# Softmax denominators by way of DRAM, two pairs of output buffers, and another order of the maximum jobs in a decoder layer

## What was changed

The sums of the first three groups are taken out of the output buffers by DMA, 32 rows of 128 (`den_c`), inverted there, stored in DRAM and read back, each head's to 32 partitions (`den_sb`); GpSimd multiplies and adds. The buffers of outputs are two pairs (`YS`), one for each parity of the group. The sums of the last group are turned by TensorE, inverted and widened by VectorE, and spread by TensorE; VectorE multiplies and adds, in the program of the next batch's entry. In a step the first two maximum jobs stand between the two pairs of scores, and only the values and further jobs behind the second pair. The copy of the causal output stands in step 5 of a group instead of step 9.

```diff
@@ -50,6 +50,7 @@
     b_rows = nc.dram_tensor("b_rows", (NS, T), F32).ap()
     rows_in = nc.dram_tensor("rows_in", (ROWS, RW), F32).ap()
     picked_rows = nc.dram_tensor("picked_rows", (NOWHERE, DM), F32).ap()
+    dens = nc.dram_tensor("dens", (2, HG, T), F32).ap()
     kept_res = nc.dram_tensor("kept_res", (NB, T, DM), F32).ap()
     kept_abel = nc.dram_tensor("kept_abel", (NB, T, DM), F32).ap()
     kept_sel = nc.dram_tensor("kept_sel", (NB, NE, T), F32).ap()
@@ -125,6 +126,9 @@
         mparts = sb("mparts", [HG * TT, 2, 3, P], BF16)
         den_sb = xn[:].rearrange("p (a t) n -> p a (t n)", a=2)
         mrest = sb("mrest", [HG * TT, P])
+        den_c = sb("den_c", [2 * HG * TT, P])
+        den_t = sb("den_t", [P, 2 * TT * HG])
+        den_wide = xn[:].rearrange("p (i a) n -> p i (a n)", i=2)
 
         m8 = sb("m8", [P, TT, 8])
         sel = sb("sel", [P, TT, NE])
@@ -291,12 +295,12 @@
             bc3_ready dt_mm abs_done sp_ready cn_mm gen_in pow_mm pow_ev b_src_ready b_stored b_ready a_done
             h_done g_done y_mm y_read u_ready outproj_mm masked qkv_mm high_ready rest_ready bp_mm bp_ready mid_ready parts_ready v_mm
             v_init v_ready ones_ready max_mm max_done mt_mm mt_read mparts_ready ring_mm ring_read pv_mm
-            pv_copied norm_ready y_ready wp_mm res_added hid_mm hid_ready eo_mm ab_mm abel_pre abel_ready
+            pv_copied y_ready wp_mm res_added hid_mm hid_ready eo_mm ab_mm abel_pre abel_ready
             sel_d sel_e sel_ready wT_mm wT_ready moeT_mm moeT_ready rot_mm noted gate_z gate_e out_ready
             stored dve_chain1 fxn_ready fxT_mm fxT_ready res_read fchain kept rows_told weighed route_ready
             mask_ready rank_mm rest_back tables numbered bias_mm bias_read ab_ready eb2_mm eb2_ready sel_back rows_mm
             rowsT_ready eo_ready summed diffed act_chain1 dve_chain2 dve_chain3 pool_chain4
-            den_ready""".split()
+            den_ready dens_out dens_kept dens_in turned_mm""".split()
         NWB, NXB, NEB, NIB, NPK, NAB = 3, 4, 3, 6, 4, 3
         S = {n: sem(n) for n in names}
         parts_stored = [sem(f"parts_stored{i}") for i in range(NPT)]
@@ -355,7 +359,7 @@
         assert used[0] == YT_AT
         YT = [ar(T) for _ in range(NG)]
         yt_end = used[0]
-        Y1, Y2, R1, R2 = ar(T), ar(T), ar(T), ar(T)
+        YS = [(ar(T), ar(T)) for _ in range(2)]
         assert used[0] <= pre_at
         ar_start(scan_at + NS * T + DT * (3 * T + 4))
         ab = ar(TT * (DM + NE)).rearrange("p (t n) -> p t n", t=TT)
@@ -756,10 +760,7 @@
         JOBS = KJOBS + HG * TT
 
         def ring(g, k, h):
-            return HG * (STEPS * g + k) + h + 2 * max(g - 1, 0) + (2 if g >= 1 and k >= 2 else 0)
-
-        def ring_den(g, i):
-            return HG * STEPS * (g + 1) + 2 * g + i + (2 * HG if g + 1 < NG else 0)
+            return HG * (STEPS * g + k) + h
 
         def scatter(pool, k):
             t, j = k // TOPK, k % TOPK
@@ -827,6 +828,22 @@
                         experts_gpsimd(pool)
 
             def tensor(pe):
+                def turned_sums():
+                    pe.wait_ge(S["pv_copied"], 2 * NG)
+                    for i, y in enumerate(YS[(NG - 1) % 2]):
+                        for t in range(TT):
+                            last = mm(bank(5)[:, (i * TT + t) * HG:(i * TT + t + 1) * HG], y[:, tok(t)],
+                                      den_sel[:, 0:P:32], i + t == 0, i + t == TT)
+                    last.then_inc(S["turned_mm"], 1)
+
+                def spread_sums():
+                    pe.wait_ge(S["den_ready"], NG)
+                    for i in range(2):
+                        for t in range(TT):
+                            last = mm(bank(6 + i)[:, tok(t)], den_wide[:, i, tok(t)],
+                                      ident[:], True, True)
+                    last.then_inc(S["turned_mm"], 1)
+
                 def project():
                     pe.wait_ge(S["y_ready"], NG)
                     for t in range(TT):
@@ -889,7 +906,11 @@
                     pe.wait_ge(S["eb2_ready"], 2)
                     pe.wait_ge(S["sel_back"], 16)
 
+                if ends:
+                    pe.wait_ge(S["ring_read"], HG * STEPS * NG)
+                    turned_sums()
                 if not begins:
+                    spread_sums()
                     project()
                     bias_rows()
                     bias(range(8))
@@ -898,9 +919,9 @@
                     pe.wait_ge(load_w, 16 * len(FIRST))
                 if begins:
                     to_columns(pe, xnE, TT * ends, 0)
+                    if ends:
+                        spread_sums()
                     pe.wait_ge(S["xT_ready"], 2 + 2 * ends)
-                    if ends:
-                        pe.wait_ge(S["ring_read"], ring_den(NG - 1, 1) + 1)
                     for m in range(2 * DT):
                         if ends and m == DT:
                             project()
@@ -1147,15 +1168,32 @@
                         nc.vector.tensor_tensor(u[:, m, :], delta[:, m, :], xs[:, m, :], ALU.mult)\
                             .then_inc(S["u_ready"], 1)
 
+                def last_sums():
+                    dve.wait_ge(S["turned_mm"], 1)
+                    fed(nc.vector.reciprocal(den_t[:], bank(5)[:, 0:2 * TT * HG]))
+                    dve.wait_ge(S["y_ready"], NG - 1)
+                    nc.vector.tensor_copy(den_wide.rearrange("p i (c n) -> p (i c) n", n=32),
+                                          den_t[:].unsqueeze(2).to_broadcast([P, 2 * TT * HG, 32]))\
+                        .then_inc(S["den_ready"], 1)
+
+                def last_heads():
+                    dve.wait_ge(S["turned_mm"], 2)
+                    y = YS[(NG - 1) % 2]
+                    fed(nc.vector.tensor_tensor(y[0], y[0], bank(6), ALU.mult))
+                    fed(nc.vector.tensor_tensor(y[1], y[1], bank(7), ALU.mult))
+                    nc.vector.tensor_tensor(YT[NG - 1], y[0], y[1], ALU.add).then_inc(S["y_ready"], 1)
+
                 if begins:
                     dve.wait_ge(x_loaded, 16 * (b + 1))
                     normalise(dve, link, x_sb, xnE)
+                if ends:
+                    last_sums()
+                if begins:
                     dve.wait_ge(S["xT_mm"], 2 + 2 * ends)
                     nc.vector.tensor_copy(xT[:, 1, :], bank(1)).then_inc(S["xT_ready"], 1)
                     link(nc.vector.memset(xp[:, :, 0:3], 0.0))
                 if ends:
-                    dve.wait_ge(S["den_ready"], NG)
-                    nc.vector.reciprocal(R2, R1).then_inc(S["norm_ready"], 1)
+                    last_heads()
                 if begins:
                     conv(0)
                     conv(1)
@@ -1469,12 +1507,24 @@
                     load_heads(2, x)
                 load_max_rows(1, CAUSAL)
                 load_max_rows(1, CONTEXT)
-                sp.wait_ge(S["pv_mm"], STEPS)
-                for x in range(4):
-                    load_heads(3, x)
-                for g in range(2, NG):
-                    for side in range(2):
-                        load_max_rows(g, side)
+                for g in range(NG - 1):
+                    sp.wait_ge(S["pv_copied"], 2 * (g + 1))
+                    for i, y in enumerate(YS[g % 2]):
+                        sp.dma_start(den_c[i * HG * TT:(i + 1) * HG * TT, :], y[HD:P:32, :])\
+                            .then_inc(S["dens_out"], 16)
+                    if g == 0:
+                        for x in range(4):
+                            load_heads(3, x)
+                    sp.wait_ge(S["den_ready"], g + 1)
+                    sp.dma_start(dens.rearrange("i h (q p) -> (i h q) p", p=P), den_c[:]).then_inc(S["dens_kept"], 16)
+                    sp.wait_ge(S["dens_kept"], 16 * (g + 1))
+                    sp.wait_ge(S["y_ready"], g)
+                    for i in range(2):
+                        sp.dma_start(den_sb[:, i, :], dens[i].unsqueeze(1).to_broadcast([HG, 32, T]))\
+                            .then_inc(S["dens_in"], 16)
+                    if g + 2 < NG:
+                        load_max_rows(g + 2, CAUSAL)
+                        load_max_rows(g + 2, CONTEXT)
 
             def gpsimd(pool):
                 nc.gpsimd.memset(VC[:, :, :, HD + 1:VW], 0.0)
@@ -1518,22 +1568,14 @@
                 all_stored(pool)
                 ones_rows(2)
                 pool.wait_ge(S["ones_ready"], 2 * NPAR)
-                for g in range(NG):
-                    if g + 1 < NG:
-                        masks(g + 1, 0)
-                        masks(g + 1, 1)
-                    pool.wait_ge(S["ring_read"], ring_den(g, 1) + 1)
-                    nc.gpsimd.tensor_tensor(R1, den_sb[:, 0, :], den_sb[:, 1, :], ALU.mult)\
-                        .then_inc(S["den_ready"], 1)
-                    if g + 1 < NG:
-                        masks(g + 1, 2)
-                    nc.gpsimd.tensor_tensor(Y1, Y1, den_sb[:, 1, :], ALU.mult)
-                    if g + 1 < NG:
```

(55 more changed lines are left out.)

## What the kernel has to compute

```python
x = x + mamba(layernorm(x))
q, k, v = heads(xn @ Wq + bq), heads(xn @ Wk + bk), heads(xn @ Wv + bv)
att = where(causal, q @ k.T * scale, -inf)
y = softmax(att) @ v
attc = heads(xn @ Wcq + bcq) @ heads(ctx @ Wck + bck).T * scale
y = y + softmax(attc) @ heads(ctx @ Wcv + bcv)
x = x + y @ Wp + bp
x = x + experts(layernorm(x))
```

## The kernel as it stood

| what | value |
|---|---|
| median of 3 runs | 1931.47 us (1931.35 to 1934.1) |
| the profiled execution's own time | 1937.27 us |
| its span | 1935.5 us |
| mean granted TensorE clock | 0.917 |
| PE busy | 1519.7 us (79%) |
| DVE busy | 1356.8 us (70%) |
| ACT busy | 852.4 us (44%) |
| POOL busy | 716.3 us (37%) |

### One profiled run, no edit

The page is one execution under the profiler, slowest core; times in us unless marked ns, Lnnn a source line. Parts: engine busy times, 40 slices in busy tenths (PEclk is TensorE's granted clock), DMA queues, the critical chain, the costliest instruction groups (busy, mean ns, idle before and its releaser), DMA issues. The chain is left out here.

```text
span 1935.5 us, 19324 instructions
## 1 busy us (share of the span) xinstructions
PE 1519.7 (79%) x6456; PEld 726.0 (38%) x6456; DVE 1356.8 (70%) x2009; ACT 852.4 (44%) x1618; POOL 716.3 (37%) x678
## 2 busy tenths in 40 slices
PE   5697789883987798884977888845677998669995
PEld 2354322231554222142544222322232221458874
DVE  5998587658995777479995876579977684434334
ACT  3543346654543356644433466544333567212211
POOL 2564332322864412226653322227644222222221
PEclk9799889996999799987999799978998899779998
DMA  4930441003002530012004420021014300247754
GB/s 134 341 105 24 112 91 42 1 1 118 20 1 70 137 62 1 1 51 85 3 1 120 107 42 2 1 88 45 1 40 125 73 10 1 66 129 247 239 171 132
DMA packets 123843, 147.17 MB, mean 76 GB/s; under 512 B 18725, under 2 KB 106542, under 8 KB 121696
## 3 DMA queue, kind: packets, MB, share of 16 engines
q1 hardware_dynamic: 120000, 137.27, 24.4%
q0 software_dynamic: 3744, 8.66, 1.2%
HBM read 96.53 MB, written 50.79 MB: 76 GB/s over the span
## 5 line engine op out<-in xcount | busy, mean ns | idle before, releaser
L166 PE MATMUL PS<-arena 128*32 128x512 f32 (+10 forms) x4150 | 862.8, 451 | 117.6 <-ACT arena L1778 30.1
L166 PEld LDWEIGHTS PS<-arena 128*32 128x32 f32 (+3 forms) x4150 | 363.9, 128 | 598.3 <-ACT arena L1778 269.7
L1778 ACT ACTIVATE arena<-PS 128x512 f32<-128x512 f32 (+3 forms) x768 | 375.3, 541 | 271.0 <-PE PS L166 269.1
L1353 POOL TENSOR_TENSOR arena<-arena 128x1024 f32<-128x1024 f32 x128 | 305.1, 2385 | 239.1 <-DVE arena L1379 139.8
L1809 DVE TENSOR_REDUCE maxs<-PS 128x1 f32<-128x1024 f32 x256 | 301.3, 1216 | 53.6 <-PE PS L166 53.3
L1379 DVE TENSOR_TENSOR_SCAN arena<-PS,arena 128x1024 f32<-128x1024 f32 x128 | 292.1, 2282 | 6.1 <-ACT PS L1328 6.1
L1328 ACT ACTIVATE PS<-arena,A_neg 128x511 f32<-128x511 f32 x256 | 165.9, 681 | 240.3 <-DVE arena L1379 191.0
L166 PE MATMUL PS<-arena,ident 128*128 128x512 f32 (+1 forms) x560 | 259.8, 590 | 5.4 <-DVE arena L1388 5.4
L1498 POOL TENSOR_SCALAR_AFFINE_SELECT arena<-arena 128x128 f32<-128x128 f32 x256 | 73.7, 300 | 324.4 <-ACT arena L1778 320.4
L1388 DVE TENSOR_TENSOR arena<-arena,PS 128x1024 f32<-128x1024 f32 x128 | 156.2, 1220 | 6.9 <-PE PS L166 2.8
L1813 DVE TENSOR_REDUCE maxs<-PS 128x1 f32<-128x512 f32 (+3 forms) x256 | 107.9, 481 | 62.8 <-PE PS L166 62.0
(11 more groups left out here) (260 smaller groups left out, 1632.1 us busy)
## 6 DMA issues: line engine op xcount, KB each, us to landing
arena<-in_ew SPq DMA_DIRECT2D x46, 512.0 KB, 4.6
arena<-stack_parts SPq DMA_DIRECT2D x288, 64.0 KB, 2.2
rows_in<-nil SPq DMA_DIRECT2D x16, 1088.0 KB, 12.5
arena<-b_rows SPq DMA_DIRECT2D x16, 1024.0 KB, 7.6
stack_parts<-arena SPq DMA_DIRECT2D x40, 384.0 KB, 2.5
arena<-stack_parts SPq DMA_DIRECT2D x96, 128.0 KB, 4.1
arena<-rows_in SPq DMA_DIRECT2D x23, 272.0 KB, 5.0
arena<-picked_rows SPq DMA_DIRECT2D x16, 256.0 KB, 3.5
```

The source lines that it names most:

```text
L166: return nc.tensor.matmul(o, l, r, start=start, stop=stop)
L1353: nc.gpsimd.tensor_tensor(b_sb[i % 2], u[:, 2 * kh:2 * kh + 2, :], Brow[:, n, :].unsqueeze(1).to_broadcast([P, 2, T]), ALU.mult).then_inc( ...
L1778: nc.scalar.activation(probs[(HG * s + h) % NPR][:, 0:N], bank(4 + n % 2)[:, 0:N], ACT.Exp, scale=HD ** -0.5).then_inc(S["ring_read"], 1)
```

## On the chip

The edit saved 1.7% of the run time.

The changed kernel takes 1900.86 us in the median (1894.71 to 1903.53), beside 1932.78 us before: a ratio of 0.9829, 95% interval 0.98 to 0.9857, or 32 us less. The forecast was 1883 us, within 1862 to 1908. The profiled execution took 1894.71 us, the fastest of its runs, so differences between the two traces come out some 10 us larger than between the medians.

What follows compares the result with a forecast made beforehand. TensorE's queue was taken to set the attention's pace, in a loop with the exponentials. 1931 - 31 (order) - 18 (denominators) - 8 (reciprocal) + 6 (batch ends) gave about 1880 us, set at 1883 for nearly full VectorE, range 1862 to 1908.

Steps and rivals of the forecast that it cites:

- The second job behind the second pair of scores costs 0.43 us a step: Context steps: moved in front of that pair, the second maximum job falls into TensorE's wait; 18 x 4 x 0.43 = 31 us.
- The terms add up: Whole kernel: 1931 - 31 - 18 - 8 + 6, about 1880 us, as if each saving came independently.
- the blocked second pair: TensorE's queue: lagging VectorE makes the second job block those scores; with a longer tail about 1950 us; slower 0.06.
- The denominators cost 1.5 us in each of 12 places, 18 us: TensorE's queue: denominators leave it, saving 1.5 us at each of 12 places, 18 us.
- The wide reciprocal costs 1 us in each of 8 places: VectorE: the 3.34 us reciprocal delaying maximum jobs shrinks to a quarter of the elements, saving 8 us.
- The DRAM round trips have slack: Denominators through DRAM: some 30 us of slack, since only the final projection and the group after the next need them.
- The end of each batch costs 1 to 2 us more, 6 us in all: Batch end: turning products, broadcast, spreading products and three VectorE operations replace the reciprocal; plus 6 us in all.
- Step terms of 57 us: Attention: the forecast savings of 31 us for the job order, 18 us for denominators and 8 us for the reciprocal.

## Afterwards

### Why the prediction was right, and which step missed

The time lay in the forecast range and the direction was right. The main cause of the measured outcome: the new way of the denominators, which takes their products out of TensorE's queue and the wide reciprocal out of VectorE's, won 17 us alone, with the dearer end of a batch counted in (1915.87 beside 1932.55 us); with it the new order of the jobs was worth another 15 us (to 1900.86 us), where without it the order was worth nothing. With the old end of a batch put back the kernel took 1880.81 us, 20 us less again.

- *The second job behind the second pair of scores costs 0.43 us a step.* Right: the late context steps went from 3.38 to 2.94 us. The number of steps was a little high: with the new denominators in place, the first three groups gained 25 us from the order (520.4 to 495.4 us, summed over the batches), not 31. One reason is that, of the steps of a group counted from 0, step 5 grew from 3.73 to 4.16 us and step 1 from 3.00 to 3.32 us.
- *The terms add up.* This failed. The new order alone changed nothing (ratio 0.9975 to 1.0016). In the second and third groups, summed over the batches, it won 18.9 us in steps 2 and 3 and from step 8 on, with the old denominators as with the new. With the old ones it lost 13.4 us again: 6.4 us in step 1, where the second pair of scores now came behind both jobs, and 7.0 us in steps 5 to 7, where VectorE was late and the jobs that waited for it held up the second pair (step 5 went from 3.72 us to 6.14 us, at a granted clock of 0.72). With the new ones these steps won 0.9 us. The last groups, which have no jobs, lost another 10.1 us at a lower clock. The prediction had the blocked second pair only as its way to a slower kernel. The Trainium skill, "TensorE: Matmul & The Clock Gate", section "Step-by-step: what each phase is for", says that matmuls stay in program order and only weight loads are pulled ahead; the trace agrees, with ScalarE idle for 2.16 us until scores came that stood behind a waiting job. That the wide reciprocal of 3.33 us was what made VectorE too late is not shown: with the reciprocal cut to a quarter the new order was worth 10.2 us (1928.47 to 1918.29 us), but it still lost 6.3 us in step 1 and 7.6 us in steps 5 to 7, and it was the last groups that kept their time. Why the clock fell in the last groups stays open.
- *The denominators cost 1.5 us in each of 12 places, 18 us.* Too low: without them the second step of the second and third groups went from 4.99 to 3.00 us and that of the last group from 4.81 to 2.57 us, 8 x 1.99 + 4 x 2.24 = 25 us. The rows that the prediction read gave 2.91 - 1.00 = 1.9 us a place, near that, and it counted less.
- *The wide reciprocal costs 1 us in each of 8 places.* Right: cut to a quarter in the kernel before, it shortened step 7 from 4.34 to 3.38 us, 7.7 us in all by the trace and 5.5 us in the median.
- *The DRAM round trips have slack.* Right: in the second group of the first batch the sums left at 288.93 us, the read of the inverses was issued at 307.32 us, GpSimd, which waited for it, multiplied from 315.29 us, and the steps in that time stayed at 2.94 us.
- *The end of each batch costs 1 to 2 us more, 6 us in all.* This is the term that was mis-sized: the kernel took 20 us less with the old end put back. The prediction took the 1 to 2 us from no row. In the first three batches 2.6 us are direct, as the input projection starts 6.86 instead of 4.29 us behind the last copy (first batch): the products that turn and spread the sums stand in TensorE's queue in front of it. In the 9 us behind the last exponential the granted clock was 0.81 instead of 1.00. In a kernel with the same end and the old order it stayed at 1.00 in the first batch, and the input projection started only 1.4 us later than before, within the 1 to 2 us; so of the direct cost the prediction left out the part that the lower clock adds. The remainder, some 2 us a batch, arises later, where TensorE ran at lower clocks in some stretches; no run separates it from the later start. It is not the price of this end in every kernel: the stretches between the attentions took 18.5 us more than before in the changed kernel, and 6.7 us more with the old order of the jobs and all else changed.

Step terms of 57 us were forecast and 57.9 us came in the attention by the traces, but by errors that cancel: 25 instead of 31 for the order, 25 instead of 18 for the denominators. That this sum came out was luck.

### What to carry to other kernels

Work moved forward in an in-order queue to fill a wait is free only while what it waits for is on time: here the same move was worth nothing or 15 us. Look first at how late the engine runs that has to answer it, step by step. Terms that share a queue are tested together, for one can be the condition of another. The hand-over between two stages, where the next stage's work stands right behind in the same queue, is worth its own sum by instructions: with the old one put back, the kernel won 52 us instead of 32.

### What the runs showed of the hardware

VectorE's reciprocal costs by elements for each partition: 3.34 us for 512, 0.93 us for 128 (on 32 partitions as on 128), 0.36 us for 32, while an elementwise product of 128x512 took 0.69 us. The Trainium skill, "VectorE: DVE Perf Modes", section "First, the fixed hardware budget", says that the reciprocal is an iterative divide with a repeat count of 8; the ratio of 3.34 to 0.69 us, 4.8, goes in that direction.

TensorE's granted clock fell in stretches where it waited or had narrow work: 0.72 in the step where its jobs stood waiting for VectorE, 0.81 over eight 4-column products, transposes and spreading products (eight transposes took 1.95 us, 1.04 us at full clock). In one batch of a kernel with the same products and the old order the clock stayed at 1.00 over them, so they did not lower it each time. It also fell to 0.60 in a group without jobs that no edit touched and that ran at 1.00 before. Its levels are 1.2 and 2.4 GHz, and these means lie between them. So the time of a stretch that no edit touches can move by microseconds (between the first two attentions the same code took 240.9 us at a granted clock of 0.92 and 245.2 us at 0.90), and the trace's clock has to be read beside each comparison.
